# Feed-forward seams: more store buffers, earlier centring, additions on GpSimd with later statistics, a last tile stored in pieces

## The chip, the cores and the metric

The kernel runs on the 8 cores of one Trainium2 chip, one sequence of the batch per core, with no exchange between cores. The metric is the device time of the slowest core in microseconds. Each core has five engines with instruction queues of their own: PE (TensorE, matrix products), DVE (VectorE), ACT (ScalarE), POOL (GpSimd) and SP (SyncE, which here only starts transfers). Each engine works its queue in order; engines wait for one another through semaphores.

## The reference

```python
# x: (8, 2048, 2048) f32, one (2048, 2048) sequence per core
x = _layernorm(x + attn(x))      # attn: LN, Q/K/V, window of 256 plus 16 global tokens, Wo, residual
x = _layernorm(x + ffn(x))

def ffn(x):                      # HID = 5632, weights int32 0..255, zero point 128
    gate = silu((x @ (wq_gate - 128).T) * s_gate)
    up   = (x @ (wq_up - 128).T) * s_up
    return ((gate * up) @ (wq_down - 128).T) * s_down
```

## The kernel before

The work of a core goes in stages, and PE's order is the order of the program text. First come the layer norm and the attention. Then `wo_tile` makes, for each of 16 tiles of 128 rows, the output projection in four groups of 16 matmuls, adds the residual, normalises the tile (L633 to L648) and stores the result to `r2sp`; the bf16 copy is transposed into `xn2t`, which holds 8 tiles for each half `p` of the sequence. Then the feed-forward runs half by half: `gate_up(0)`, `down_a`, `gate_up(1)`, `down_b`.

`gate_up` has 44 blocks (`hb`), each with one gate and one up weight tile of 128x2048 and two column halves: four groups of 16 matmuls (L691), then Silu on ACT (L701) and the product on DVE (L705) into `hmid`. Weights come as int32 by POOL's transfers, which cast to bf16, into three buffers (`load_gu`), and DVE subtracts 128 (`center`, L672). In the program text the loads and the centring of blocks 0 and 1 stand behind all 16 output tiles.

The down projection has 44 chunks `k`: four column blocks `e4` of 512 columns, each of 11 chunks (`ck`). A chunk is one weight tile, used by eight groups of four matmuls (L738), one for each row tile `ti`, and each `ti` has its own PSUM bank for the 11 chunks. When a chunk is done, `after_chunk` queues the load of a later chunk on POOL (4 chunks ahead in the first half, 10 in the second) and the centring of chunk `k + 2` on DVE.

In `down_a`, at the end of a column block, DVE scales each bank into one of three buffers and SP stores that to `v2sp`:

```python
s = nv[0] % 3
bfree[ti] = op("dve", ... v2st[s] <- pb[ti] * sd_bc ..., t1, t_sd, t_gu[(0, NHB - 1)], s_v2s[s].tok)
t_v2s[(e4, ti)] = dma("sp", s_v2s[s], v2_dram[e4, ti], v2st[s][:, :], bfree[ti])
```

The first group of the next column block waits for `bfree[ti]`. The layer norm of this half is done later, while `gate_up(1)` runs (`ln3_load`, `ln3_tile`). In `down_b` the residual lies in SBUF (`v2bt`, one buffer for each tile), and `evac` queues three operations on DVE for each bank: the scaling into one of two buffers `silt` (L815), the addition to `v2bt` (L818) and the statistics (L821). The last column block is done tile by tile: ten chunks for one `ti`, `evac`, then `finish_tile` with bn_aggr, square root on ACT, reciprocal, normalisation (L827) and one store by SP. Chunks 33 to 43 are the last column block; chunk 33 is still done for all tiles at once, and the centrings of chunks 36 to 43 are queued after it.

Of the kernel before, what the change touches and what calls it, by code (L numbers as in the profile page):

```python
# [6 lines left out]
F32 = mybir.dt.float32  # L7
# [4 lines left out]
ALU = mybir.AluOpType  # L12
bfdt = ml_dtypes.bfloat16

D = 2048
# [14 lines left out]
KB = 1024  # L30
# [14 lines left out]
class Queues:  # L45
# [16 lines left out]
    def op(self, who, fn, *toks, inc=True):  # L62
        need = self._need(who, toks)
        sem = self.done[who] if inc else None
        if sem is not None:
            sem.n += 1
        self.q[who].append((need, fn, sem, 1))
        return (sem, sem.n) if sem is not None else None

    def dma(self, who, sem, out, in_, *toks):  # L70
        need = self._need(who, toks)
        sem.n += 16
        self.q[who].append((need, lambda e: e.dma_start(out=out, in_=in_), sem, 16))  # L73
        return (sem, sem.n)
# [18 lines left out]
def build_nc():  # L93
    nc = bass.Bass("TRN2", target_bir_lowering=False)
# [9 lines left out]
    wg_in = nc.dram_tensor("wg", [NHB, 128, D], I32, kind="ExternalInput").ap()  # L104
    wu_in = nc.dram_tensor("wu", [NHB, 128, D], I32, kind="ExternalInput").ap()
# [12 lines left out]
    def sems(name, n):  # L118
        return [Sem(nc, "%s%d" % (name, i)) for i in range(n)]
# [11 lines left out]
    s_r2s = sems("s_r2s", 2)  # L131
    s_gu = sems("s_gu", 3)
    s_wd = sems("s_wd", 10)
    s_v2s = sems("s_v2s", 3)
    s_v2l = sems("s_v2l", 2)
    s_r2l = sems("s_r2l", 2)
    s_r2b = sems("s_r2b", 8)
    s_out = sems("s_out", 2)

    Q = Queues({"pe": Sem(nc, "s_pe"), "dve": Sem(nc, "s_dve"), "act": Sem(nc, "s_act"),  # L140
                "sp": None, "pool": None})
    op, dma = Q.op, Q.dma

    from contextlib import ExitStack
# [17 lines left out]
    def at(name, cols, dt, off):  # L162
        return nc.alloc_sbuf_tensor_at(name, [128, cols], dt, offset=base + off)
# [34 lines left out]
    v1t = [at("v1t%d" % i, D, F32, WD + 8 * KB * i) for i in range(2)]  # L198
    silt = [at("silt%d" % i, 512, F32, TP + 2 * KB * i) for i in range(2)]
    sd_bc = at("sd_bct", D, F32, SD)  # L200
    v2st = [at("v2st%d" % i, 512, F32, X2 + 2 * KB * i) for i in range(3)]
    v2at = [at("v2at%d" % i, D, F32, X2 + 8 * KB * i) for i in range(2)]
    r2at = [at("r2at%d" % i, D, F32, X2 + 16 * KB + 8 * KB * i) for i in range(2)]
    v2bt = [at("v2bt%d" % i, D, F32, X2 + 8 * KB * i) for i in range(8)]
# [1 line left out]
    def stat_slot(i):  # L206
        o = i * 32
        return dict(st=smt[:, o:o + 24], ag=smt[:, o + 24:o + 26], mean=smt[:, o + 24:o + 25],
                    var=smt[:, o + 25:o + 26], sq=smt[:, o + 26:o + 27],
                    rstd=smt[:, o + 27:o + 28], blk=lambda k: smt[:, o + 6 * k:o + 6 * k + 6])  # L210
# [51 lines left out]
    bfree = {}  # L262
# [304 lines left out]
    t_attn_act = (Q.done["act"], Q.done["act"].n)  # L567


    t_aob = {}  # L570
    t_aofree = {}
    t_x = {}
# [43 lines left out]
    def wo_tile(tt):  # L616
# [35 lines left out]
            load_x(tt + 2)  # L652
        return t1

    for tt in range(NT):
        t_wo_done = wo_tile(tt)


    t_gul = {}
    t_guw = {}  # L660
    t_gu = {}
    t_h = {}
    sil_free = {}
    nsil = [0]

    def load_gu(p, hb, *toks):
        s = hb % 3
        dma("pool", s_gu[s], gut[s][0][:, :], wg_in[hb], t_attn_pe, *toks)
        t_gul[(p, hb)] = dma("pool", s_gu[s], gut[s][1][:, :], wu_in[hb])

    def center(tile, *toks):
        return op("dve", lambda e: e.tensor_scalar(tile[:, :], tile[:, :], -128.0, None,  # L672
                                                   ALU.add), *toks)

    def center_gu(p, hb):
        center(gut[hb % 3][0], t_gul[(p, hb)])
        t_guw[(p, hb)] = center(gut[hb % 3][1])

    ngrp = [0]

# [64 lines left out]
    def after_chunk(p, k, t1, tail_hook):  # L745
        t_dn[(p, k)] = t1
        n = nwd(p)
        if k + n < 4 * NCK:
            load_wd(p, k + n, t1)
        tail_hook(k)  # L750
        if k + 2 < 4 * NCK:
            center_wd(p, k + 2)
# [3 lines left out]
    nv = [0]  # L756

    def down_a(hook):
        for k in range(4 * NCK):
            e4, ck = k // NCK, k % NCK  # L760
            for ti in range(8):
                t1 = down_mm(0, k, ti, ck == 0, ck == NCK - 1, t_h[0],
                             bfree.get(ti) if ck == 0 else None)
                if ck == NCK - 1:
                    s = nv[0] % 3
                    nv[0] += 1
                    bfree[ti] = op("dve", lambda e, s=s, ti=ti, e4=e4: e.tensor_tensor(  # L767
                        v2st[s][:, :], pb[ti][:, :], sd_bc[:, e4 * 512:(e4 + 1) * 512], ALU.mult),
                        t1, t_sd, t_gu[(0, NHB - 1)], s_v2s[s].tok)
                    t_v2s[(e4, ti)] = dma("sp", s_v2s[s], v2_dram[e4, ti], v2st[s][:, :],  # L770
                                          bfree[ti])
            after_chunk(0, k, t1, hook)
# [30 lines left out]
    def down_b():  # L803
        t_res = {}
        for ti in range(8):
            t_res[ti] = dma("sp", s_r2b[ti], v2bt[ti][:, :],
                            r2_dram[(8 + ti) * 128:(9 + ti) * 128, :],
                            t_r2[8 + ti], t_gu[(1, NHB - 1)], t_lnst[6], t_lnst[7])
        t_st = {}

        def evac(e4, ti, t1):
            s = ti % 2
            vs = v2bt[ti][:, e4 * 512:(e4 + 1) * 512]
            sl = stat_slot(ti)
            bfree[ti] = op("dve", lambda e: e.tensor_tensor(  # L815
                silt[s][:, :], pb[ti][:, :], sd_bc[:, e4 * 512:(e4 + 1) * 512], ALU.mult),
                t1, sil_free.get(s))
            t2 = op("dve", lambda e: e.tensor_tensor(vs, vs, silt[s][:, :], ALU.add),  # L818
                    bfree[ti], t_res[ti])
            sil_free[s] = t2  # L820
            t_st[ti] = op("dve", lambda e: e.bn_stats(sl["blk"](e4), vs), t2)  # L821

        def finish_tile(ti):
            sl = stat_slot(ti)
            v = v2bt[ti]
            t3 = rstd_of(sl, t_st[ti])
            t4 = op("dve", lambda e: e.tensor_scalar(v[:, :], v[:, :], sl["mean"], sl["rstd"],  # L827
                                                     ALU.subtract, ALU.mult), t3)
            dma("sp", s_out[ti % 2], out_dram[(8 + ti) * 128:(9 + ti) * 128, :], v[:, :], t4)

        none = lambda k: None
        for k in range(3 * NCK + 1):
            e4, ck = k // NCK, k % NCK
            for ti in range(8):
                t1 = down_mm(1, k, ti, ck == 0, ck == NCK - 1, t_h[1],
                             bfree.get(ti) if ck == 0 else None)
                if ck == NCK - 1:
                    evac(e4, ti, t1)
            after_chunk(1, k, t1, none)
        for k in range(3 * NCK + 3, 4 * NCK):  # L840
            center_wd(1, k)
        for ti in range(8):
            for k in range(3 * NCK + 1, 4 * NCK):
                t1 = down_mm(1, k, ti, False, k == 4 * NCK - 1)
            evac(3, ti, t1)
            finish_tile(ti)

    load_gu(0, 0)
    load_gu(0, 1)
    center_gu(0, 0)  # L850
    center_gu(0, 1)

    def hook_a(hb):
        if hb == 1:
# [106 lines left out]
```

How the kernel before makes its waits and increments, by code:

```python
            def body(e, items=self.q[who]):  # L82
                for need, fn, sem, k in items:
                    for s, n in need:
                        e.wait_ge(s.h, n)
                    if fn is not None:
                        ins = fn(e)
                        if sem is not None:
                            ins.then_inc(sem.h, k)
```

## Time and profile before

| | |
|---|---|
| median of 3 runs (lowest, highest) | 3164.86 us (3164.79, 3170.51) |
| the profiled execution | 3181.17 us |
| span of its cores, first to last instruction | 3147.6 to 3179.6 us, core 3 the longest |
| PE busy, core 3 | 3006.8 us, 95% of the span |
| DVE, ACT, POOL busy | 1110.2 (35%), 608.5 (19%), 179.7 us (6%) |
| chain that ended last | PE 90%, DMA 4%, DVE 2%, ACT 2% |

The profile is that of core 3. A wait is put down to the instruction that ended last before the waiting one could start. A queue in the profile is an engine's own instruction stream; a transfer appears there when it is issued, and its landing is told by the DMA views. POOL's issue instructions of weight loads (L73, the line of the helper that records every transfer) each wait for the matmuls that free their buffer.

### The profile page before, as it was taken

How to read it: one execution, taken by the hardware profiler on the slowest of the kernel's cores; microseconds unless marked ns; L12 is line 12 of the kernel's file. 1: busy time of each engine (PE TensorE's matmuls, PEld its weight loads, DVE VectorE, ACT ScalarE, POOL GpSimd, SP SyncE). 2: the span in 40 equal slices, each digit the busy share in tenths (PEclk: the TensorE clock that was granted, in tenths of full speed). 3: DMA queues.
4: the chain of work that ended last, by engine and by line, in shares of the span. 5: the costliest groups of instructions: out<-in, count | busy, mean ns of one | idle time of the engine just before them, and what ended most of it. 6: DMA issues, size and time to landing. Idle time of an engine off the chain costs nothing.

```text
span 3179.6 us, 43200 instructions; the slowest of 8 cores (3147.6 to 3179.6 us)
## 1 busy us (share of the span) xinstructions
PE 3006.8 (95%) x16928; PEld 1536.0 (48%) x16928; DVE 1110.2 (35%) x2158; ACT 608.5 (19%) x1316; POOL 179.7 (6%) x325
## 2 busy tenths in 40 slices
PE   3899999999995999899999999999999999999998
PEld 2456665666563444344444444444444444444443
DVE  4434555555554455211121111111222223313224
ACT  2533434443443111110101010000111111100000
POOL 0000000000000000000000000001000000010000
PEclk9679999999996999999999999999999999999999
DMA  6224324321303543334443444456655555448442
GB/s 177 80 43 71 56 46 76 59 43 32 50 13 79 171 159 146 79 71 77 80 78 72 76 80 68 95 96 126 167 125 115 112 119 119 102 104 178 68 72 113
DMA packets 93512, 293.55 MB, mean 92 GB/s; under 512 B 8960, under 2 KB 33792, under 8 KB 81920
## 3 DMA queue, kind: packets, MB, share of 16 engines
q0 software_dynamic: 46224, 172.05, 32.4%
q1 hardware_dynamic: 46224, 118.50, 10.6%
q8 instruction: 138, 2.26, 0.3%
q14 instruction: 62, 0.51, 0.1%
q10 hardware_dynamic: 864, 0.23, 0.0%
HBM read 412.45 MB, written 50.33 MB: 146 GB/s over the span
## 4 chain that ended last, share of the span: by engine, by line
PE 90%; DMA 4%; DVE 2%; ACT 2%; issue 2%; ACTq 0%; DVEq 0%; POOL 0%; SPq 0%; POOLq 0%
PE pb L691 38%; PE pb L738 17%; PE pb L316 15%; PE pb L348 7%; PE pb L625 7%; PE pb L430 2%; PE pb L449 2%; DMA sutt<-suv 1%; ACT xnfmt L292 1%; PE pb L396 1%; DMA v2sp<-v2st 1%; DMA wdt<-wd 1%; DMA aobt<-aosp 1%; PE pb L600 1%; DVE v2bt L818 0%
## 5 line engine op out<-in xcount | busy, mean ns | idle before, releaser
L691 PE MATMUL pb<-xn2t,wgt 128*128 128x512 bf16 x2816 | 640.0, 381 | 10.3 <-DVE wut L672 10.3
L691 PE MATMUL pb<-xn2t,wut 128*128 128x512 bf16 x2816 | 636.5, 379 | 0.0
L316 PE MATMUL pb<-xnfmt,wqkt 128*128 128x512 bf16 x2048 | 540.1, 390 | 6.3 <-ACT qbt L324 3.3
L738 PE MATMUL pb<-wdt,hmidt 128*128 128x512 bf16 x2048 | 458.1, 385 | 28.8 <-DVE v2st L767 13.0
L705 DVE SCALAR_TENSOR_TENSOR hmidt<-pb,sutt,silt 128x512 bf16<-128x512 f32 x176 | 132.1, 751 | 901.2 <-PE pb L691 898.1
L691 PEld LDWEIGHTS pb<-xn2t,wgt 128*128 128x128 bf16 x2816 | 276.2, 98 | 345.5 <-issue 15.9
L691 PEld LDWEIGHTS pb<-xn2t,wut 128*128 128x128 bf16 x2816 | 275.6, 98 | 332.2
L701 ACT ACTIVATE silt<-pb,sgtt 128x512 f32<-128x512 f32 x176 | 120.2, 687 | 1314.2 <-PE pb L691 1314.1
L738 PEld LDWEIGHTS pb<-wdt,hmidt 128*128 128x128 bf16 x2048 | 200.8, 99 | 283.9 <-issue 52.4
L348 PE MATMUL pb<-wvt,xnfmt 128*128 128x256 bf16 x2048 | 265.5, 277 | 0.5 <-DVE vbt L360 0.5
L316 PEld LDWEIGHTS pb<-xnfmt,wqkt 128*128 128x128 bf16 x2048 | 178.4, 99 | 155.9 <-issue 38.5
L625 PE MATMUL pb<-woTt,aobt 128*128 128x512 bf16 x1024 | 225.1, 381 | 29.3 <-DMA aobt<-aosp 29.3
L412 ACT ACTIVATE smx<-pb,rsumt 128x400 f32<-128x400 f32 (+2 forms) x256 | 147.1, 574 | 443.6 <-DVE rsumt L420 441.2
L348 PEld LDWEIGHTS pb<-wvt,xnfmt 128*128 128x128 bf16 x2048 | 191.5, 99 | 29.7 <-issue 2.2
L409 DVE TENSOR_TENSOR pb<-pb,maskt 128x256 f32<-128x256 f32 (+1 forms) x256 | 106.2, 415 | 264.6 <-PE pb L398 262.6
L625 PEld LDWEIGHTS pb<-woTt,aobt 128*128 128x128 bf16 x1024 | 99.8, 98 | 147.7 <-issue 31.5
L738 PE MATMUL pb<-wdx,hmidt 128*128 128x512 bf16 x768 | 169.0, 381 | 0.3 <-DVE wdx L672 0.3
L410 DVE TENSOR_REDUCE rsumt<-pb 128x1 f32<-128x400 f32 (+2 forms) x256 | 140.8, 550 | 26.8 <-DVE pb L409 0.5
L434 ACT COPY ptt<-pb 128x512 bf16<-128x512 bf16 (+2 forms) x256 | 142.8, 558 | 4.0 <-PE pb L430 3.9
L73 POOL DMA_DIRECT2D wgt<-wg x88 | 47.3, 538 | 1502.4 <-PE pb L691 1057.1
L672 DVE TENSOR_SCALAR wdt<-wdt 128x2048 bf16<-128x2048 bf16 x64 | 43.0, 691 | 226.8 <-DMA wdt<-wd 226.8
L738 PEld LDWEIGHTS pb<-wdx,hmidt 128*128 128x128 bf16 x768 | 75.4, 98 | 92.7 <-issue 3.1
(71 smaller groups left out, 1857.2 us busy)
## 6 DMA issues: line engine op xcount, KB each, us to landing
wgt<-wg POOLq DMA_DIRECT2D x88, 512.0 KB, 5.9
wut<-wu POOLq DMA_DIRECT2D x88, 512.0 KB, 7.9
wdt<-wd POOLq DMA_DIRECT2D x64, 512.0 KB, 5.5
xt<-x SPq DMA_DIRECT2D x16, 1024.0 KB, 6.5
v1t<-x SPq DMA_DIRECT2D x16, 1024.0 KB, 5.9
r2sp<-v1t SPq DMA_DIRECT2D x16, 1024.0 KB, 3.9
wdx<-wd POOLq DMA_DIRECT2D x24, 512.0 KB, 6.0
wqkt<-wk POOLq DMA_DIRECT2D x16, 512.0 KB, 6.5
```

Of the source, the lines that this page charges most:

```text
L316: t1 = op("pe", lambda e, dc=dc: e.matmul(pb[bank][:, :], w[:, dc * 128:(dc + 1) * 128], xnfm[:, dc * T + b * 512:dc * T + (b + 1) * 512], ...
L348: t1 = op("pe", lambda e, dc=dc: e.matmul(pb[bank][:, 0:256], xnfm[:, dc * T + tt * 128:dc * T + (tt + 1) * 128], wvt[:, dc * 256:(dc + 1) ...
L409: t2 = op("dve", lambda e: e.tensor_tensor(edge, edge, mk, ALU.add), t1, t_const)
L410: t3 = op("dve", lambda e: e.tensor_reduce(r[:, 0:1], pb[bank][:, lo:SW], AX.X, ALU.max, negate=True), t2, t_exp.get(u - 3))
L412: sfree[u] = t_exp[u] = op("act", lambda e: e.activation(s[:, lo:SW], pb[bank][:, lo:SW], AF.Exp, bias=r[:, 0:1], scale=1.0, accum_out=r[: ...
L430: ins = e.transpose(trb[k][:, j * 128:(j + 1) * 128], pn[u % 3][:, j * 128:(j + 1) * 128], ident[:, :])
L434: bfree[k] = t_pt[u] = op("act", lambda e: e.copy(pt[u % 3][:, lo:512], trb[k][:, lo:512]), t_t[u], t_pv.get(units[u - 3]) if u >= 3 else ...
L625: ins = e.matmul(pb[bank][:, :], aob[b % 3][:, hc * 256 + half * 128:hc * 256 + half * 128 + 128], woT[:, (e4 * ND + hc) * 512:(e4 * ND + ...
L691: ins = e.matmul(pb[bank][:, :], w[gu][:, dc * 128:(dc + 1) * 128], xn2[p][:, dc * 1024 + tc * 512:dc * 1024 + tc * 512 + 512], start=(dc ...
L701: bfree[bg] = op("act", lambda e, bg=bg, s=s: e.activation(silt[s][:, :], pb[bg][:, :], AF.Silu, scale=sgt[:, hb:hb + 1]), tg, sil_free.ge ...
L705: bfree[bu] = sil_free[s] = op("dve", lambda e, bu=bu, s=s, hsl=hsl: e.scalar_tensor_tensor(hsl, pb[bu][:, :], sut[:, hb:hb + 1], silt[s][ ...
L738: ins = e.matmul(pb[ti][:, :], hmid[:, hb * 1024 + ti * 128:hb * 1024 + (ti + 1) * 128], wdt[k % nwd(p)][:, j * 512:(j + 1) * 512], start= ...
```

## The change

It has four parts.

- `down_a` has eight store buffers with eight semaphores in place of three.
- The gate and up loads of blocks 0 and 1 are queued ahead of the output tiles, and their centring behind tiles 10 and 11. The helper functions move up for that.
- In `down_b` the addition of the first three column blocks goes to POOL, which gets a semaphore of its own for it. The statistics leave `evac`: those of a column block are queued behind the second chunk of the next one; those of the third stand behind chunk 33. In the last column block addition and statistics stay on DVE, in the old order.
- The last tile is normalised and stored in four pieces of 512 columns, issued by SP and ACT in turn.

```diff
-    s_v2s = sems("s_v2s", 3)
+    s_v2s = sems("s_v2s", 8)
...
-                "sp": None, "pool": None})
+                "sp": None, "pool": Sem(nc, "s_pool")})
...
-    v2st = [at("v2st%d" % i, 512, F32, X2 + 2 * KB * i) for i in range(3)]
+    v2st = [at("v2st%d" % i, 512, F32, X2 + 2 * KB * i) for i in range(8)]
...
+    load_gu(0, 0)
+    load_gu(0, 1)
     for tt in range(NT):
         t_wo_done = wo_tile(tt)
+        if tt in (10, 11):
+            center_gu(0, tt - 10)
...
                 if ck == NCK - 1:
-                    s = nv[0] % 3
+                    s = nv[0] % 8
...
         t_st = {}
+        t_add = {}
 
         def evac(e4, ti, t1):
             s = ti % 2
             vs = v2bt[ti][:, e4 * 512:(e4 + 1) * 512]
-            sl = stat_slot(ti)
             bfree[ti] = op("dve", lambda e: e.tensor_tensor(
                 silt[s][:, :], pb[ti][:, :], sd_bc[:, e4 * 512:(e4 + 1) * 512], ALU.mult),
                 t1, sil_free.get(s))
-            t2 = op("dve", lambda e: e.tensor_tensor(vs, vs, silt[s][:, :], ALU.add),
-                    bfree[ti], t_res[ti])
-            sil_free[s] = t2
-            t_st[ti] = op("dve", lambda e: e.bn_stats(sl["blk"](e4), vs), t2)
+            who = "pool" if e4 < 3 else "dve"
+            t_add[ti] = sil_free[s] = op(who, lambda e: e.tensor_tensor(vs, vs, silt[s][:, :], ALU.add),
+                                         bfree[ti], t_res[ti])
+
+        def stats(e4, ti):
+            sl = stat_slot(ti)
+            t_st[ti] = op("dve", lambda e: e.bn_stats(
+                sl["blk"](e4), v2bt[ti][:, e4 * 512:(e4 + 1) * 512]), t_add[ti])
...
             t3 = rstd_of(sl, t_st[ti])
-            t4 = op("dve", lambda e: e.tensor_scalar(v[:, :], v[:, :], sl["mean"], sl["rstd"],
-                                                     ALU.subtract, ALU.mult), t3)
-            dma("sp", s_out[ti % 2], out_dram[(8 + ti) * 128:(9 + ti) * 128, :], v[:, :], t4)
+            n = 4 if ti == 7 else 1
+            w = D // n
+            for q in range(n):
+                part = v[:, q * w:(q + 1) * w]
+                t4 = op("dve", lambda e, part=part: e.tensor_scalar(
+                    part, part, sl["mean"], sl["rstd"], ALU.subtract, ALU.mult), t3)
+                dma(("sp", "act")[q % 2], s_out[(ti + q) % 2],
+                    out_dram[(8 + ti) * 128:(9 + ti) * 128, q * w:(q + 1) * w], part, t4)
...
             after_chunk(1, k, t1, none)
+            if ck == 1 and e4 > 0:
+                for ti in range(8):
+                    stats(e4 - 1, ti)
+        for ti in range(8):
+            stats(2, ti)
         for k in range(3 * NCK + 3, 4 * NCK):
             center_wd(1, k)
         for ti in range(8):
             for k in range(3 * NCK + 1, 4 * NCK):
                 t1 = down_mm(1, k, ti, False, k == 4 * NCK - 1)
             evac(3, ti, t1)
+            stats(3, ti)
             finish_tile(ti)
-
-    load_gu(0, 0)
-    load_gu(0, 1)
-    center_gu(0, 0)
-    center_gu(0, 1)
```

## Rows read from the trace of the kernel before

**Rows 1.** Waits of PE, core 3: us in total, times, longest.

```profile
PE pb L738 <- DVE v2st L767: 13.0, 5, 4.4
PE pb L691 <- DVE wut L672: 10.3, 2, 6.9
PE pb L738 <- DVE silt L815: 9.9, 12, 1.2
```

**Rows 2.** Windows, PE: stretch, its length, PE busy (instructions), granted clock, DMA share, GB/s.

```profile
2080.00:2086.00 6.00, 5.20 (x14) 0.53 0.39 78
```

**Rows 3.** Timeline of POOL in the first down projection: start, us, instruction [idle before].

```profile
1919.08 0.53 POOL L73 DMA_DIRECT2D wdt<-wd  x1 [46.67 <-PE pb L738]
...
2098.53 0.53 POOL L73 DMA_DIRECT2D wdt<-wd  x1 [6.38 <-PE pb L738]
...
2139.97 0.53 POOL L73 DMA_DIRECT2D wdt<-wd  x1 [6.38 <-PE pb L738]
...
2201.71 0.53 POOL L73 DMA_DIRECT2D wdt<-wd  x1 [6.38 <-PE pb L738]
```

**Rows 4.** Timeline where gate/up begins.

```profile
1291.53 0.69 DVE L672 TENSOR_SCALAR wgt<-wgt 128x2048 bf16<-128x2048 bf16 x1
...
1292.96 5.65 PE L691 MATMUL pb<-xn2t,wgt 128*128 128x512 bf16 x16 [6.87 <-DVE wut L672]
...
1298.45 3.62 PE L691 MATMUL pb<-xn2t,wut 128*128 128x512 bf16 x16
```

**Rows 5.** Timeline of POOL at the end of the attention.

```profile
1005.91 0.53 POOL L73 DMA_DIRECT2D wgt<-wg  x1 [142.91 <-PE pb L449]
```

**Rows 6.** Timeline of PE at two stops of the first down projection.

```profile
1996.79 13.50 PE L738 MATMUL pb<-wdt,hmidt 128*128 128x512 bf16 x54 [4.32 <-DVE v2st L767]
...
2202.88 34.69 PE L738 MATMUL pb<-wdt,hmidt 128*128 128x512 bf16 x160 [1.71 <-DVE wdt L672]
```

**Rows 7.** DMA from 1980 to 2000 us: queues (share of 16 engines), issues (landing).

```profile
q0 software_dynamic: 288, 1.05, 39.6%
q1 hardware_dynamic: 1152, 2.10, 27.6%
...
wdt<-wd POOLq DMA_DIRECT2D x2, 512.0 KB, 7.1
```

**Rows 8.** Timeline of DVE and PE in the second down projection.

```profile
2917.44 0.69 DVE L815 TENSOR_TENSOR silt<-pb,sd_bct 128x512 f32<-128x512 f32 x1 [16.86 <-PE pb L738]
2918.30 0.69 DVE L818 TENSOR_TENSOR v2bt<-v2bt,silt 128x512 f32<-128x512 f32 x1 [0.17 <-DVE silt L815]
2919.10 0.69 DVE L821 BATCH_NORM_STATS2 smt<-v2bt 128x6 f32<-128x512 f32 x1
2919.71 0.67 DVE L815 TENSOR_TENSOR silt<-pb,sd_bct 128x512 f32<-128x512 f32 x1
...
3099.86 6.76 PE L738 MATMUL pb<-wdx,hmidt 128*128 128x512 bf16 x24 [0.32 <-DVE wdx L672]
...
3174.02 1.35 DVE L827 TENSOR_SCALAR v2bt<-v2bt,smt 128x2048 f32<-128x2048 f32 x1
```

**Rows 9.** Timeline of POOL in the second down projection.

```profile
2854.78 0.53 POOL L73 DMA_DIRECT2D wdt<-wd  x1 [5.39 <-PE pb L738]
...
3088.02 0.53 POOL L73 DMA_DIRECT2D wdt<-wd  x1 [6.38 <-PE pb L738]
...
3100.08 0.95 POOL L73 DMA_DIRECT2D wdt<-wd  x1 [11.53 <-PE pb L738]
```

**Rows 10.** DMA from 3170 to 3180 us, issues: count, KB each, us to landing.

```profile
out<-v2bt SPq DMA_DIRECT2D x1, 1024.0 KB, 3.9
```

**Rows 11.** DMA from 2228 to 2241 us, issues.

```profile
v2sp<-v2st SPq DMA_DIRECT2D x8, 256.0 KB, 2.1
```

**Rows 12.** Spans of the cores: us, mean granted clock.

```profile
core 2: 3167.5 us, clock 0.970
```

**Rows 13.** Waits of PE, core 2.

```profile
PE pb L738 <- DVE v2st L767: 8.8, 3, 4.4
```

More of the change, by code:

```diff
@@ L567, in build_nc, with load_gu, center, center_gu @@
     t_attn_act = (Q.done["act"], Q.done["act"].n)
+    t_gul = {}
+    t_guw = {}
+    t_gu = {}
+    t_h = {}
+    sil_free = {}
+    nsil = [0]
+    def load_gu(p, hb, *toks):
+        s = hb % 3
+        dma("pool", s_gu[s], gut[s][0][:, :], wg_in[hb], t_attn_pe, *toks)
+        t_gul[(p, hb)] = dma("pool", s_gu[s], gut[s][1][:, :], wu_in[hb])
+    def center(tile, *toks):
+        return op("dve", lambda e: e.tensor_scalar(tile[:, :], tile[:, :], -128.0, None,
+                                                   ALU.add), *toks)
+    def center_gu(p, hb):
+        center(gut[hb % 3][0], t_gul[(p, hb)])
+        t_guw[(p, hb)] = center(gut[hb % 3][1])
     t_aob = {}
@@ L653, in wo_tile @@
         return t1
+    load_gu(0, 0)
+    load_gu(0, 1)
     for tt in range(NT):
         t_wo_done = wo_tile(tt)
[L659 to L677, printed above, removed]
+        if tt in (10, 11):
+            center_gu(0, tt - 10)
     ngrp = [0]
```

## Prediction

> **What bounds the kernel now.** I read the profile page first: TensorE (PE) is busy for 95% of the span and the chain that ended last is 90% PE, so only time in which PE stands still, or runs at its lower clock, can be won. The waits of PE then say where it stands in the feed-forward half. Three entries belong to this change: the wait for the evacuation of the first down projection (L767) 13.0 us, for the centring of gate and up weights (L672) 10.3 us, and for the evacuation of the second down projection (L815) 9.9 us [rows 1]. I then opened the timeline at each of these places, because a wait also costs what follows it: after the stop before 2080.8 us the granted clock was 0.53 over 6 us, mostly the lower level of 1.2 GHz [rows 2].
>
> For whole stalls, clock included, I use GpSimd's (POOL's) queue as a ruler: it issues one weight load per finished chunk (eight groups of four matmuls). Undisturbed, six chunks take 2139.97 - 2098.53 = 41.44 us, 6.907 each [rows 3], so a group takes 0.86 us and a matmul 0.216.
>
> **Seam 1, attention output to gate/up.** The first gate matmul begins at 1292.96 after 6.87 us of waiting for centring, which stands on VectorE (DVE) behind the last tile's normalisation and begins only at 1291.53. Its 16 matmuls then take 5.65 us, the next 16 take 3.62 [rows 4]. The diff queues the four centrings (0.69 us each) behind tiles 10 and 11, where DVE waits for PE anyway. Their loads are not earlier in effect: they waited only for attention before, too, and POOL issued them at 1005.91, with nothing of POOL's between [rows 5]. So they have landed long before tile 10, and four queue places cost nothing; without that idle DVE time they would cost 2 x 1.3 us there. Banks, xn2t and the Silu scale are ready; the load of block 2 still follows block 0 by the same distance, so that later stop stays. Gain 6.87 + (5.65 - 3.62) = 8.9 us.
>
> **Seam 2, first down projection.** With three store buffers, DVE's fourth evacuation waits for the first store, and PE's next group waits for DVE (4.32 us before 1996.79) [rows 6]. Between the ends of chunk 0 (1919.08) and chunk 38 (2201.71) lie 282.63 us; 38 x 6.907 = 262.5, so the three seams cost 20.2 us [rows 3]. With eight buffers a buffer comes back 76 us later, and each evacuation ends some 0.9 us after its group, while PE returns to that bank 6.0 us after. What is late next is the stores, which now stand in one heap beside the weight loads. In the 20 us from 1980, eight stores took 27.6% of the DMA engines (5.5 us) and two loads 39.6% (4.0 us each), a load landing after 7.1 us [rows 7]. Two chunks (13.8 us) thus hold 5.5 + 8.0 = 13.5 us of transfers; and a load has two chunks before its centring is due and one more before PE needs it, 20.7 us, so even behind all the stores (5.5 + 7.1 = 12.6 us) it is in time. I take the whole 20.2. The 1.71 us stop before 2202.88 comes from the six prefetched gate/up loads and stays [rows 6].
>
> **Seam 3, second down projection.** Now DVE does multiply, add and statistics for each tile, 2.27 us from one multiply to the next (2917.44 to 2919.71) [rows 8], against 0.86 us on PE. Chunks 0 to 32 take 3088.02 - 2854.78 = 233.24 us, 12.2 more than 32 x 6.907; the third seam takes 12.06 - 6.91 = 5.15 more [rows 9], and the 24 matmuls behind it 6.76 us where 24 x 0.216 + 0.17 = 5.35 would do [rows 8]: 1.4. Together 18.8 us.
>
> After the change DVE multiplies, POOL adds, and there are two product buffers, so multiply i waits for add i - 2. No row shows a POOL addition. From below I bound it by DVE's own add, 0.69 us, from above by DVE's present three operations, 2.27 us [rows 8]. I take 1.35, about twice DVE's add: the same operands, one behind the other. Let p be this pace, and time zero the end of tile 0's last group. Add i ends at about 0.85 + (i + 1)p, so the last multiply ends at 1.64 + 6p (0.79 for it and its hand-over). PE needs that bank at 14 x 0.86 = 12.1. At p = 1.35 it is free at 9.7; a stall begins at p = 1.74.
>
> Queued behind these waits are, on POOL, the next weight loads (at most 5 us later, ten buffers deep), and on DVE the centrings. The statistics after the second chunk have two chunks to spare. At the third seam there is less: DVE runs multiply 7 (to 9.7), two centrings (1.3, at 0.61 to 0.69 each), eight statistics (0.61 apart, 4.9, the last not before the last add at 11.65) and only then the centring of chunk 36: 9.7 + 1.3 + 4.9 + 0.7 = 16.6. PE wants it after chunk 33 and two groups, 6.05 + 6.91 + 1.73 = 14.7. That is a new stall of 1.9 us; a stop of 1.71 us was followed by 160 matmuls in 34.69 us, full speed [rows 6], so no clock on top. At p = 0.69 it vanishes; at 2.27 see the rivals.
>
> The Trainium skill (GPSIMD Engine Reference, section 3.1) speaks against the move: it puts a two-input elementwise operation at about 2.6 cycles per element, half of VectorE's speed. By 2.6 cycles at its 1.2 GHz I estimate 1.11 us for 512 columns; the last stall would be 0.5 us and the whole gain 1.4 us larger. No run here shows it yet.
>
> POOL's load issue grew from 0.53 (3088.02) to 0.95 us at 3100.08, where DVE was centring [rows 9]; so the two engines disturb each other, by 0.4 us at such a meeting, which can add that much to the last stall. The Trainium skill (SBUF — State Buffer, section "Who interferes with whom") says that a VectorE instruction in a two-port mode and a GpSimd one exclude each other for the whole instruction; the trace agrees in kind. By that rule one addition more, 1.35 us, would enter the last stall and the gain fall by as much.
>
> **Tail.** The last normalisation takes 1.35 us (3174.02) [rows 8] and its 1 MB store lands 3.9 us after issue [rows 10]. In four pieces the first store starts after about 0.4 us; the transfer itself is as long (256 KB stores alone land after 2.1 us [rows 11]). The last piece is ready no earlier than now: 1.4 + 2.1 = 3.5 from below, 0.4 + 3.9 + 0.3 = 4.6 from above, against 5.25 now. I take 0.9.
>
> **Sum.** 8.9 + 20.2 + 18.8 - 1.9 + 0.9 = 46.9 us for core 3, whose execution took 3181.17 us: 3134.3. That execution lies 16.3 above the median 3164.86. The second slowest core, at 3167.5 us [rows 12], is nearer to it; it waits 8.8 us instead of 13.0 for the store buffers [rows 13], so about 42.7 for it. I take 45 between the two: 3164.9 - 45 = **3120 us**.
>
> **Rivals.**
> *POOL is slower than 1.74 but below 4.* At p = 2.27 each seam stalls by 6p + 1.64 - 12.1 = 3.2 us, three times 9.6. At the third, the last add ends at 19.0, the centring of chunk 36 at about 22 against a need at 17.9: 4 us and some 1.5 of clock instead of 1.9. The gain falls by 13 to about 32: 3133. For it: nothing in the trace shows POOL doing arithmetic; 0.18.
> *POOL becomes the bound (other side).* From p of about 4 the three stalls (13.5 us each, 1.5 of clock) and the last one eat all 49 us of gains. At p = 5: 3 x (19.5 + 1.5) + 3 = 66 lost, 3164.9 - 48.8 + 66 = 3182. Against it: it would need six times DVE's price; 0.05.
> *The stores take the loads' place.* If loads landed a chunk late, half of seam 2 would stay: 3130. The transfer shares above leave little room for backlog (13.5 of 13.8 us), but the margin of 20.7 speaks against it; 0.08.
> *Early centring does nothing*, because something else released at 1292.9, such as the last tile's own banks: 3129. Those were last written by matmuls ended at 1286; 0.04.
> *No change at all*: 0.02, were every stall replaced. *More than forecast* (below 3112): 0.03.
>
> **Numbers.** The forecast, 3112 to 3128, has 0.60. The range 3108 to 3140 also takes in the stores, the centring and most of the slower POOL, and the few us between runs. 0.2% is 6.3 us, about what can be told from no change: faster 0.93, same 0.02, slower 0.05.
>
> **What will show it.** PE's waits for L767 gone, with equal 6.91 us steps on POOL's ruler; no wait for centring before the first gate matmul and 16 matmuls in 3.6 us there; POOL additions with a pace of 1.1 to 1.5 us; no wait for the multiply, but one of about 2 us for a centring at the third seam; a last span piece near 4.4 us. An addition above 1.74 us, loads that land after 15 us or more, or a first POOL addition with a start-up time of several us would make the forecast too low.

## The result

The changed kernel took 3121 us (3118.8, 3120.8 and 3123.4) where the kernel before took 3164.8, 3164.9 and 3170.5: means 3121.0 and 3166.7, 45.7 us less. The ratio on record is 0.985, with a 95% interval of 0.982 to 0.988 (38 to 56 us less). All times here are those of executions in which no core's clock was disturbed. The forecast was 3120 us, 45 less.

The page of the changed kernel is that of core 2, span 3119.2 us. Waits of PE in the feed-forward half (line numbers have moved: L583 is the centring, L696 gate/up, L743 the down projections):

```profile
PE pb L743 <- DVE wdt L583: 4.3, 2, 2.5
PE pb L743 <- DVE wdx L583: 2.6, 1, 2.6
PE pb L696 <- DVE wut L583: 1.4, 1, 1.4
```

Of the three entries of [rows 1] the waits for the store buffers and for the multiply are gone, and 1.4 us is left of the wait for gate/up centring, before block 2. What stands there now are stops for weights. The timeline of PE shows the seams one by one:

```profile
1268.07 3.62 PE L646 MATMUL pb<-woTt,aobt 128*128 128x512 bf16 x16
1271.53 3.62 PE L696 MATMUL pb<-xn2t,wgt 128*128 128x512 bf16 x16
...
1884.14 269.52 PE L743 MATMUL pb<-wdt,hmidt 128*128 128x512 bf16 x1248 [1.18 <-DVE hmidt L710]
2156.17 36.38 PE L743 MATMUL pb<-wdt,hmidt 128*128 128x512 bf16 x160 [2.51 <-DVE wdt L583]
...
3009.36 27.79 PE L743 MATMUL pb<-wdt,hmidt 128*128 128x512 bf16 x128
3036.98 1.89 PE L743 MATMUL pb<-wdx,hmidt 128*128 128x512 bf16 x8
3041.48 5.23 PE L743 MATMUL pb<-wdx,hmidt 128*128 128x512 bf16 x16 [2.61 <-DVE wdx L583]
```

The first gate matmuls follow the output projection without a gap and at full pace, 3.62 us where [rows 4] had 5.65. The first down projection runs 1248 matmuls, over all three seams, in one piece. The second has no stop between its first matmul, which waits 1.82 us for a weight, and the last column block; there PE waits 2.61 us for the centring of chunk 36, and on this core the 16 matmuls behind it take 5.23 instead of 3.62, at a granted clock of 0.50, the lower level, to begin with. On POOL's ruler [rows 3]:

```profile
1892.07 0.53 POOL L73 DMA_DIRECT2D wdt<-wd  x1 [46.67 <-PE pb L743]
...
2154.20 0.53 POOL L73 DMA_DIRECT2D wdt<-wd  x1 [6.38 <-PE pb L743]
```

38 chunks take 262.1 us, where 38 x 6.907 = 262.5: nothing of the 20.2 is left. Timeline of DVE and POOL at the third seam of the second down projection:

```profile
3025.14 10.30 POOL L824 TENSOR_TENSOR v2bt<-v2bt,silt 128x512 f32<-128x512 f32 x8 [0.74 <-DVE silt L820]
...
3033.26 2.73 DVE L583 TENSOR_SCALAR wdx<-wdx 128x2048 bf16<-128x2048 bf16 x2
...
3035.91 4.83 DVE L829 BATCH_NORM_STATS2 smt<-v2bt 128x6 f32<-128x512 f32 x8
```

Eight additions take 10.30 us, a pace of 1.28 (1.35 was taken). The two centrings take 2.73 us; six of the same kind take 3.70 us, 0.62 each, in a run without additions on POOL (below). The tail:

```profile
3114.19 1.91 DVE L840 TENSOR_SCALAR v2bt<-v2bt,smt 128x512 f32<-128x512 f32 x4
```

From there to the end of the span are 5.0 us, 5.6 before (3174.02 to 3179.6).

### The profile page after: what moved, and what is told of

The parts are those of the page before. It is cut to its first block, busy times and chain, and to the rows that moved or that the text cites. A ratio compares the mean times of both kernels' runs of the same rounds, so it can differ in the third digit from the quotient of the medians.

```text
span 3119.2 us, 43216 instructions; the slowest of 8 cores (3108.7 to 3119.2 us)
## 1 busy us (share of the span) xinstructions
PE 2973.5 (95%) x16928; PEld 1525.7 (49%) x16928; DVE 1098.2 (35%) x2137; ACT 606.8 (19%) x1316; POOL 213.1 (7%) x349
## 4 chain that ended last, share of the span: by engine, by line
PE 91%; DMA 4%; ACT 2%; issue 1%; DVE 1%; POOL 0%; ACTq 0%; DVEq 0%; POOLq 0%; SPq 0%
PE pb L696 39%; PE pb L743 18%; PE pb L316 14%; PE pb L646 7%; PE pb L348 7%; PE pb L449 2%; PE pb L430 2%; DMA sutt<-suv 1%; PE pb L396 1%; ACT xnfmt L292 1%; DMA wdt<-wd 1%; DMA aobt<-aosp 1%; PE pb L621 1%; PE pb L370 0%; DMA wut<-wu 0%
## 5 line engine op out<-in xcount | busy, mean ns | idle before, releaser
L696 PE MATMUL pb<-xn2t,wgt 128*128 128x512 bf16 x2816 | 636.5, 379 | 1.4 <-DVE wut L583 1.4
L696 PE MATMUL pb<-xn2t,wut 128*128 128x512 bf16 x2816 | 636.5, 379 | 0.0
L316 PE MATMUL pb<-xnfmt,wqkt 128*128 128x512 bf16 x2048 | 529.9, 384 | 6.3 <-ACT qbt L324 3.3
L743 PE MATMUL pb<-wdt,hmidt 128*128 128x512 bf16 x2048 | 446.0, 380 | 5.5 <-DVE wdt L583 4.3
L696 PEld LDWEIGHTS pb<-xn2t,wgt 128*128 128x128 bf16 x2816 | 274.8, 98 | 334.2 <-issue 1.9
L696 PEld LDWEIGHTS pb<-xn2t,wut 128*128 128x128 bf16 x2816 | 275.1, 98 | 332.7
L743 PEld LDWEIGHTS pb<-wdt,hmidt 128*128 128x128 bf16 x2048 | 200.2, 98 | 249.5 <-issue 9.1
L348 PE MATMUL pb<-wvt,xnfmt 128*128 128x256 bf16 x2048 | 258.6, 272 | 2.1 <-DMA wvt<-wv 1.6
L743 PE MATMUL pb<-wdx,hmidt 128*128 128x512 bf16 x768 | 169.3, 382 | 2.6 <-DVE wdx L583 2.6
L583 DVE TENSOR_SCALAR wdt<-wdt 128x2048 bf16<-128x2048 bf16 x64 | 45.0, 721 | 232.1 <-DMA wdt<-wd 232.1
L743 PEld LDWEIGHTS pb<-wdx,hmidt 128*128 128x128 bf16 x768 | 75.3, 98 | 94.9 <-issue 5.3
```

The lines of the kernel that those rows point to most:

```text
L316: t1 = op("pe", lambda e, dc=dc: e.matmul(pb[bank][:, :], w[:, dc * 128:(dc + 1) * 128], xnfm[:, dc * T + b * 512:dc * T + (b + 1) * 512], ...
L348: t1 = op("pe", lambda e, dc=dc: e.matmul(pb[bank][:, 0:256], xnfm[:, dc * T + tt * 128:dc * T + (tt + 1) * 128], wvt[:, dc * 256:(dc + 1) ...
L696: ins = e.matmul(pb[bank][:, :], w[gu][:, dc * 128:(dc + 1) * 128], xn2[p][:, dc * 1024 + tc * 512:dc * 1024 + tc * 512 + 512], start=(dc ...
L743: ins = e.matmul(pb[ti][:, :], hmid[:, hb * 1024 + ti * 128:hb * 1024 + (ti + 1) * 128], wdt[k % nwd(p)][:, j * 512:(j + 1) * 512], start= ...
```

## The experiments

My theory was the sum of the prediction: four independent parts, each worth the stop that it removes, and POOL's addition of use only as long as its pace stays under 1.74 us. The rivals: the parts cover one another's stops; the gain of the second down projection comes from POOL's help as such; early loads, not early centring, did the first seam. Kernels of one group ran on one chip, and each was timed against the kernel before.

### One part undone at a time

**Old evacuation.** Multiply, addition and statistics together on DVE.

```diff
-            who = "pool" if e4 < 3 else "dve"
+            who = "dve"
...
                     evac(e4, ti, t1)
+                    stats(e4, ti)
...
-            if ck == 1 and e4 > 0:
-                for ti in range(8):
-                    stats(e4 - 1, ti)
-        for ti in range(8):
-            stats(2, ti)
```

> The changed kernel with the evacuation of the second down projection as before: multiply, addition and statistics in one go on VectorE. My theory, by the sum of the prediction less the new stop as it was measured (18.8 less 2.6 and 1.6): 14.6 us above the changed kernel, 3137 us, with the waits of PE for the multiply back at about 10 us. If the parts are not independent (a part covers another's stop) it is less than 10 or more than 20.

**Three buffers.** `sems("s_v2s", 3)`, three `v2st`, `nv[0] % 3`.

> The changed kernel with three store buffers in the first down projection. My theory: the 20.2 us of the three seams come back on a core like that of the profile before, 16 on others: 3138 to 3142 us, with 9 to 13 us of waits of PE for the evacuation. If the early centring or the later order of transfers had removed part of it, less than 10.

**Late centring.**

```diff
-        if tt in (10, 11):
-            center_gu(0, tt - 10)
+    center_gu(0, 0)
+    center_gu(0, 1)
```

> The changed kernel with the four centrings of gate/up blocks 0 and 1 behind the last output tile (their loads stay early). My theory: only the queue place on VectorE counts, so the 6.87 us wait and the 2.0 us of lower clock come back, 8.9 us, 3131 us. Rival: the early queueing of the loads did it; then nothing changes.

**One store.** `n = 1` for the last tile.

> The changed kernel with the last tile normalised at once and stored by one transfer. My theory: the time from the start of the last normalisation to the end of the span is 5.6 us as before, 5.0 in four pieces: 0.6 us, below what the times can tell, to be read from the span's end. The prediction had 0.9.

Measured, as ratio to the kernel before (interval) and median time; that of the kernel before was 3165.2 us in this group:

| undone | ratio | us | above "one store" |
|---|---|---|---|
| one store | 0.9861 (0.9845 to 0.9876) | 3120.3 | |
| late centring | 0.9891 (0.9873 to 0.9908) | 3129.0 | 8.7 |
| old evacuation | 0.9907 (0.9886 to 0.9929) | 3135.3 | 15.0 |
| three buffers | 0.9926 (0.9908 to 0.9944) | 3140.3 | 20.0 |

"One store" stands for the changed kernel here, which did not run in this group; by their tails they differ by half a microsecond: with one store the last normalisation starts at 3112.67 and the span ends at 3118.2, 5.5 us. The three differences add up to 43.7 us, and 44.9 were won in this group. The intervals of neighbours in the table overlap, so a single difference is good to a few us only; the executions behind them do not overlap (3119.8 to 3121.9, 3128.2 to 3132.8, 3133.7 to 3136.9, 3139.1 to 3143.2). As far as that tells, the parts are independent. Their waits are where they were; the waits of PE of old evacuation and of three buffers, and the timeline of PE with late centring:

```profile
PE pb L743 <- DVE silt L820: 10.7, 12, 1.2
```

```profile
PE pb L743 <- DVE v2st L772: 14.4, 6, 4.9
```

```profile
1275.91 5.91 PE L696 MATMUL pb<-xn2t,wgt 128*128 128x512 bf16 x16 [6.87 <-DVE wut L583]
```

With the loads early and the centring late the 6.87 us stop is back to the hundredth: the loads' place is worth nothing.

### The additions on VectorE, the statistics late

```diff
-            who = "pool" if e4 < 3 else "dve"
+            who = "dve"
```

> The changed kernel with the additions of the second down projection back on VectorE; the later statistics stay. My theory: what counts is only that a tile's work on VectorE fits under PE's return to its bank. With multiply and addition on VectorE (1.4 to 1.6 us a tile) the eighth multiply ends at 10.6 to 11.7 us after the first tile's last group, PE needs the bank at 12.1: no stop at the first two seams, and GpSimd was not needed there. At the third seam two centrings (1.3) and eight statistics (4.9) follow the last addition at about 12.4, so the centring of chunk 36 ends at about 19.3 against a need at 14.7: a stop of 4.6 us and some 2 of clock, where the changed kernel has 2.6 and 1.6. Time about 2 to 3 us above the changed kernel, 3124 us. The two centrings there take 0.6 to 0.7 us each, not 2.73 for both. Rival: the gain comes from GpSimd taking work from VectorE: then PE waits for the multiply at all three seams again, and 10 us or more of the gain are lost, 3132 us or more.

Ratio 0.9855 (0.9836 to 0.9874), 3123.1 us where the kernel before took 3169.3. The timeline of DVE and PE:

```profile
3027.86 0.68 DVE L820 TENSOR_TENSOR silt<-pb,sd_bct 128x512 f32<-128x512 f32 x1
3028.65 0.69 DVE L824 TENSOR_TENSOR v2bt<-v2bt,silt 128x512 f32<-128x512 f32 x1
3029.26 0.68 DVE L820 TENSOR_TENSOR silt<-pb,sd_bct 128x512 f32<-128x512 f32 x1
...
3037.63 1.29 DVE L583 TENSOR_SCALAR wdx<-wdx 128x2048 bf16<-128x2048 bf16 x2
3038.83 4.84 DVE L829 BATCH_NORM_STATS2 smt<-v2bt 128x6 f32<-128x512 f32 x8
```

```profile
3044.41 1.01 PE L743 MATMUL pb<-wdx,hmidt 128*128 128x512 bf16 x2 [3.39 <-DVE wdx L583]
```

No wait for the multiply is left in this run either, so the rival falls: POOL's help was not needed, moving the statistics was enough. The other half, additions on POOL with the statistics left in their old place, was not run; whether POOL's help alone would have been enough is open. A pair of multiply and addition takes 1.40 us on DVE and fits under PE's return. At the last seam the stop is 3.39 us instead of 2.61 (4.6 were expected; DVE's pairs ended earlier than worked out). And without additions on POOL the two centrings take 1.29 us instead of 2.73: the 1.44 between them is the meeting of the two engines.

### A second addition on GpSimd

A second addition of the same size, whose result nobody uses, before the product buffer is free. The output does not depend on it.

```diff
+            if e4 < 3:
+                sil_free[s] = op("pool", lambda e: e.tensor_tensor(
+                    silt[s][:, :], silt[s][:, :], vs, ALU.add), t_add[ti])
```

> The changed kernel with a second addition on GpSimd for each tile, whose result nobody uses, before the product buffer is free: GpSimd's pace goes from 1.28 to about 2.56 us. The prediction's formula (the last multiply ends at 1.64 + 6p, PE needs its bank at 12.1) gives a stop of 4.9 us at each of the three seams, first of all at the later tiles, with 1.5 to 2 us of lower clock behind each: 18 to 22 us above the changed kernel, 3140 to 3144 us. If the pace of GpSimd matters only far higher, or if GpSimd's additions run beside each other, there is no wait for the multiply and the time stays at 3122.

Ratio 0.9939 (0.9923 to 0.9955), 3148.4 us: about 27 above the changed kernel. The timeline of PE at the first seam:

```profile
2872.18 10.52 PE L743 MATMUL pb<-wdt,hmidt 128*128 128x512 bf16 x48
2883.16 1.02 PE L743 MATMUL pb<-wdt,hmidt 128*128 128x512 bf16 x4 [0.46 <-DVE silt L820]
2885.79 1.02 PE L743 MATMUL pb<-wdt,hmidt 128*128 128x512 bf16 x4 [1.60 <-DVE silt L820]
2888.42 1.86 PE L743 MATMUL pb<-wdt,hmidt 128*128 128x512 bf16 x4 [1.61 <-DVE silt L820]
2891.05 16.49 PE L743 MATMUL pb<-wdt,hmidt 128*128 128x512 bf16 x68 [0.77 <-DVE silt L820]
2907.37 41.60 PE L743 MATMUL pb<-wdx,hmidt 128*128 128x512 bf16 x192
```

The groups come 2.63 us apart, POOL's pace, and the stops, of the last four tiles as expected, add up to 4.4 us; 4.9 were expected at a pace of 2.56. The formula is better tested by the time at which the last bank is free, because PE's slower matmuls take up part of the wait. Tile 0's last group ends at 2873.21 (2872.18 + 1.03), and tile 7's group begins at 2891.05, 17.8 us later; 1.64 + 6 x 2.63 gives 17.4. At the pace of 1.28 no stop is seen. So the turning point lies between the two measured paces, and the formula, 0.4 us off at one end, puts it near 1.7 us; 1.28 stands below it by some 0.4 us, no more.

From 2872.18 to 2907.37 are 35.2 us for 128 matmuls that need 27.6, so the seam costs 7.6 us: 4.4 of stops, 2.5 of clock (1.86 us where four matmuls take 1.02, and 16.49 us for 68 that take 14.85 at full pace; the granted clock from 2888 to 2891 us was 0.50, the lower level) and 0.7 at the four restarts, 0.17 each, the surplus that the prediction counts for every stretch of matmuls. The clock was expected at 1.5 to 2 us. The whole run is 27 us above the changed kernel where 18 to 22 were expected; the stop for the centring of chunk 36, which the expectation left out, grew as well, from 2.61 to 3.85 us.

At the third seam of this run the statistics stand beside POOL's additions. Timeline of DVE and POOL:

```profile
3061.24 4.83 DVE L832 BATCH_NORM_STATS2 smt<-v2bt 128x6 f32<-128x512 f32 x8
3062.59 1.27 POOL L827 TENSOR_TENSOR silt<-silt,v2bt 128x512 f32<-128x512 f32 x1
```

Neither is slower than alone.

### The last seam: statistics behind the centrings

```diff
-        for ti in range(8):
-            stats(2, ti)
         for k in range(3 * NCK + 3, 4 * NCK):
             center_wd(1, k)
+        for ti in range(8):
+            stats(2, ti)
```

> The changed kernel with the eight statistics of the third column block queued behind the centrings of chunks 36 to 43 in place of ahead of them. My theory: the 2.61 us stop at the third seam and the 1.6 us of lower clock behind it come from these statistics in VectorE's queue; the centring of chunk 36 would end at about 12.5 us, before the 14.7 at which PE wants it, and the statistics before the first tile's evacuation at 21.6. The stop goes, about 4 us, 3118 us. Rival: it is the meeting of centrings with GpSimd's additions that makes them late; then the stop shrinks to 1 us or so but stays, and ten centrings beside additions are slower still.

Run twice, the second time beside the changed kernel:

> The changed kernel itself, as a yardstick for the two runs beside it: 0.985 of the kernel before, some 3121 to 3123 us. The stop at the third seam of the second down projection is 2.6 us with some 1.6 of clock, the one before chunk 39 of the first 1.7 to 2.8.

> Statistics behind the centrings, beside the changed kernel on one chip. The stop at the third seam is known to go; by it the time should be 4 us lower, 0.13%, at the edge of what the times can tell. If the time is the same, the 4 us were given back in the last tiles or by other cores.

Ratios 0.9849 (0.9835 to 0.9863), and in the second group 0.9853 (0.9837 to 0.9868) beside 0.9862 (0.9846 to 0.9878) for the changed kernel; there the medians are 3118.0 and 3121.2 us, 3.2 apart, which the intervals don't separate. In the changed kernel's trace of this second group cores 4 to 7 have the stop at the third seam as expected, 2.61 to 2.63 us, and the one before chunk 39 at 0.7 to 2.8. The timeline separates the two orders, first run, third seam:

```profile
3036.98 5.16 DVE L583 TENSOR_SCALAR wdx<-wdx 128x2048 bf16<-128x2048 bf16 x6
...
3040.72 5.34 PE L743 MATMUL pb<-wdx,hmidt 128*128 128x512 bf16 x24
```

PE runs through, at full pace; on four other cores of this execution a stop of 0.2 to 1.5 us for a later weight has come in its place. The six centrings take 5.16 us instead of 3.7: the meeting is still there, and no longer decides.

### Three orders changed

Statistics as above; the load of gate/up block 2 queued ahead of block 3's; the six prefetched loads spread.

```diff
-        if hb + 3 < NHB:
+        if hb + 3 < NHB and (p, hb) != (0, 0):
             load_gu(p, hb + 3, t1)
...
             load_gu(0, 2, t_n2free[NT - 1], t_n2free[NT - 2])
+            load_gu(0, 3, t_gu[(0, 0)])
...
-        if k == 4 * NCK - 10:
-            for hb in range(3):
-                load_gu(1, hb, t_gu[(0, NHB - 1)])
+        if k in (4 * NCK - 10, 4 * NCK - 8, 4 * NCK - 6):
+            load_gu(1, (k - 4 * NCK + 10) // 2, t_gu[(0, NHB - 1)])
```

> The changed kernel with three orders changed: statistics behind the centrings as in the run before; the load of gate/up block 2 queued ahead of that of block 3; and the six prefetched gate/up loads at the end of the first down projection spread over chunks 34, 36 and 38 in place of all at 34. My theory: all three stops are waits for a queue place or for transfers in one heap. Gains: 4 us at the third seam, 2.5 us of stop and 1.7 of clock before chunk 39, 0 to 1.5 us (by core) before block 2: 7 to 9 us, 3113 to 3115 us. Rival: the transfers themselves are the limit; then the stop before chunk 39 moves to a later chunk or to the first blocks of the second half, and only the 4 us of the third seam are won, 3118 us.

Ratio 0.9828 (0.9814 to 0.9842), 3114.3 us, 6.4 below the run with the statistics alone on the same chip. Timeline of PE:

```profile
1885.59 304.05 PE L743 MATMUL pb<-wdt,hmidt 128*128 128x512 bf16 x1408 [1.18 <-DVE hmidt L710]
...
3043.73 1.02 PE L743 MATMUL pb<-wdt,hmidt 128*128 128x512 bf16 x4 [1.73 <-DVE wdt L583]
```

All 1408 matmuls of the first down projection now run in one piece, and no wait for gate/up centring is left, on any of the eight cores: those stops were heaps in a queue. But at chunk 43 there is a stop of 1.73 us on this core (0.6 to 1.7 us on five cores, none on three). I put it down to POOL, where the loads of chunks 42 and 43 wait behind the additions, and took the additions away from this kernel (`who = "dve"`). The timeline of POOL in this run bears out only half of that reading: the load of chunk 42 goes out right behind the additions, but the issue of chunk 43's waits for PE:

```profile
3034.78 0.90 POOL L73 DMA_DIRECT2D wdt<-wd  x1 [1.52 <-PE pb L743]
```

> The run with three orders changed, with the additions on VectorE as well. There a stop of 1.73 us was left in the last column block: the loads of chunks 42 and 43 stood in GpSimd's queue behind the additions. My theory: without additions on GpSimd these loads go out at once and centrings and additions no longer meet; the centring of chunk 36 ends at 14.2 us after the first tile's last group (eight pairs at 1.40, 12.4, two centrings 1.2, one more 0.6), before the 14.7 at which PE wants it. No stop is left in the second down projection but the first: 1 to 3 us less than with three orders changed, 3111 to 3113 us, 8 to 11 below the changed kernel. Rival: GpSimd's help is worth something at the last seam: the centrings come too late by 1 us or more, and the late statistics hold up the first tile's evacuation; the time stays at 3115 or rises.

Ratio 0.9837 (0.9823 to 0.9851), 3112.8 us beside 3121.2 for the changed kernel. The time is as expected, the reason is not: the stop stayed, 1.60 us here and 1.6 to 1.9 on all eight cores, so a place behind the additions is not what makes it. Timeline of POOL, DVE and PE:

```profile
3030.04 3.70 DVE L583 TENSOR_SCALAR wdx<-wdx 128x2048 bf16<-128x2048 bf16 x6
...
3032.24 3.42 POOL L73 DMA_DIRECT2D wdt<-wd  x1 [6.38 <-PE pb L743]
3033.65 1.89 DVE L583 TENSOR_SCALAR wdt<-wdt 128x2048 bf16<-128x2048 bf16 x3
...
3041.07 1.02 PE L743 MATMUL pb<-wdt,hmidt 128*128 128x512 bf16 x4 [1.60 <-DVE wdt L583]
```

POOL begins to issue that load in time, but the issue takes 3.42 us, until DVE's centrings in a row are over. So a gap was put among them, two of the statistics behind the centring of chunk 37:

```diff
-        for k in range(3 * NCK + 3, 4 * NCK):
+        for k in range(3 * NCK + 3, 3 * NCK + 5):
             center_wd(1, k)
-        for ti in range(8):
+        for ti in range(2):
+            stats(2, ti)
+        for k in range(3 * NCK + 5, 4 * NCK):
+            center_wd(1, k)
+        for ti in range(2, 8):
             stats(2, ti)
```

> The run with three orders changed and no addition on GpSimd, with two of the eight statistics put between the centrings of chunks 37 and 38. In the run without it GpSimd's issue of the load of chunk 43 took 3.42 us in place of 0.53, beside nine centrings in a row on VectorE, and PE stopped 1.60 us for that weight. My theory: centrings hold GpSimd's issue back and statistics do not; the issue falls into the gap of 1.2 us and takes 0.5 to 1.1 us, the weight lands 2.3 us or so earlier, and the stop of 1.60 goes. Time 1 to 2 us lower, not to be told from the times, only from the rows. Rival: the issue is slow for another reason, such as two loads in flight; then it stays above 2 us and so does the stop.

The timelines of POOL, DVE and PE at the same place:

```profile
3029.22 2.49 DVE L583 TENSOR_SCALAR wdx<-wdx 128x2048 bf16<-128x2048 bf16 x4
3031.42 0.53 POOL L73 DMA_DIRECT2D wdt<-wd  x1 [6.38 <-PE pb L743]
3031.63 1.28 DVE L829 BATCH_NORM_STATS2 smt<-v2bt 128x6 f32<-128x512 f32 x2
...
3039.35 5.34 PE L743 MATMUL pb<-wdx,hmidt 128*128 128x512 bf16 x24
3044.53 3.62 PE L743 MATMUL pb<-wdt,hmidt 128*128 128x512 bf16 x16
3047.99 5.34 PE L743 MATMUL pb<-wdx,hmidt 128*128 128x512 bf16 x24
```

In both runs the issue begins 2.20 us after the first of these centrings; here the statistics follow 0.21 us later, and it takes 0.53 us again. PE passes chunk 43 without a stop, 16 matmuls in 3.62. All eight cores agree: 3.42 to 3.43 us and a stop without the gap, 0.53 us and none with it. That the row of centrings holds the issue back here is shown; why as long as 3.42 us is not, for in the kernel before an issue beside a row of nine took 0.95 us ([rows 9]). Ratio 0.9822 (0.9804 to 0.984); the executions took 3109.3 to 3111.4 us. It is the best version, some 11 us below the changed kernel on another chip. Its interval overlaps those of the two kernels before it, so that the last stop is gone is shown by the row, and that the time fell with it is not.

## Why the prediction was right

The sum of the forecast held because its parts are independent, as far as the runs tell, and each was near: 43.7 us for the three parts undone one by one, and about 0.6 us of tail, make 44.3; 45.7 were measured, with an interval of 38 to 56. That the forecast of 45 lies within 1 us of it is partly luck. Each term came out a little lower than forecast, 2.6 us together, and the choice of 45 between two cores took 1.9 of that back.

It was right to take the 45 from the median and not from the page. In the traces core 3's first gate matmul could have begun at 1286.09 before and begins at 1266.07 after, 20 us earlier, and this is no gain of the change: its granted clock from 80 to 160 us was 0.69 before and 0.83 after, in a stretch that the change leaves alone.

**Seam 1.** Forecast 8.9, measured 8.7. Both terms were there: the wait of 6.87 us and the slow 16 matmuls behind it. That the loads' earlier place gives nothing held too: early loads with late centring left the whole stop.

**Seam 2.** Forecast 20.2, measured 20.0. The ruler showed it in the changed kernel as the prediction said, 262.1 us for 38 chunks. The heap of stores stayed hidden, as the margin of 20.7 us in the working had it. The DMA view of the changed kernel from 1950 to 1970 us (count, size, median us to landing) counts as many stores as [rows 7]:

```profile
v2sp<-v2st SPq DMA_DIRECT2D x8, 256.0 KB, 7.8
wdt<-wd POOLq DMA_DIRECT2D x3, 512.0 KB, 7.9
```

A load lands after 7.9 us (the median of three) instead of 7.1, far below 20.7; the rival of displaced loads falls.

**Seam 3.** Forecast 18.8 - 1.9 = 16.9, measured 15.0. POOL's pace, the one number that no row showed, was taken as 1.35 from DVE's 0.69 and measured 1.28; the first two seams have no stop, as the 1.74 us turning point had it. From the Trainium skill (GPSIMD Engine Reference, section 3.1) the prediction had worked out an estimate of 1.11; the runs show more, 1.86 times DVE's own addition, near the half speed that the section gives.

The term that was mis-sized is the new stall at the third seam: 1.9 us with no clock behind it in the forecast, 2.61 us and 1.6 of clock (5.23 - 3.62) in the trace of core 2; 18.8 less these is 14.6, near the 15.0. Two errors lie in it. First, I priced a meeting of DVE and POOL at 0.4 us, from the one row of a load issue. A meeting of DVE's centrings with additions costs about one addition: 2.73 us for two against 1.29 without them, 1.44 more, where an addition is 1.28. The Trainium skill (SBUF — State Buffer, section "Who interferes with whom") says that a VectorE instruction in a two-port mode and a GpSimd one exclude each other for the whole instruction. The 1.44 us agree with it; in which mode the centrings run, no row shows. DVE's last multiply ended earlier than worked out, which took part of this back. Second, I took from a stop of 1.71 us, which left the clock alone, that one of this size costs no clock. On core 2 stops of 2.51 and 2.61 us were both followed by matmuls at the lower level: 36.38 us for 160 after the first, where [rows 6] have 34.69. But the length of the stop does not decide it. Timeline of PE on core 7 in the same execution, at the same two places:

```profile
2157.20 34.69 PE L743 MATMUL pb<-wdt,hmidt 128*128 128x512 bf16 x160 [3.17 <-DVE wdt L583]
...
3040.85 3.61 PE L743 MATMUL pb<-wdx,hmidt 128*128 128x512 bf16 x16 [2.63 <-DVE wdx L583]
```

Both are full pace, at a granted clock of 1.00. Behind the stop at the third seam, 2.60 to 2.63 us on every core, five of the eight cores lost nothing, and three lost 1.6 to 1.7 us. So "no clock on top" was true of most cores and not of the slowest; what decides between them, no run shows. With the statistics behind the centrings the stall and its clock are gone, and PE runs through; of the time, 3.2 us lie between the medians, which the intervals don't separate.

**The stop before chunk 39** was to stay as it was, 1.71 us. It grew to 2.51 with 1.7 of clock on the profiled core. It comes from the heap of six prefetched loads: spread, the first down projection runs in one piece, on all eight cores of each of the three kernels that have them spread. Its size differs by core: none on two cores and 1.2 to 3.5 us on the others before, 0.9 to 3.6 us on all eight after. That another core was profiled (core 3 before, core 2 after) does not explain the growth, for core 3 itself went from 1.71 to 2.81 us. Why it grew was not settled.

**Tail.** Forecast 0.9 us, measured about 0.6 from the normalisation to the end, 5.0 against 5.6. The four pieces of the normalisation take 1.91 us where one took 1.35, 0.56 more; I had counted 1.4 for them. The piece was forecast at 4.4 us and came out at 5.0, because it had been 5.6 before and not 5.25, and because the gain is smaller. The run with one store did not take longer than the changed kernel, so in the time of the whole kernel the part doesn't show.

**The rivals.** POOL slower than 1.74: with two additions for each product, 2.63 us, the last bank is free 17.8 us after tile 0's last group where 1.64 + 6p gives 17.4, and the clock adds 2.5 at the first seam where I had allowed 1.5. So the rival would have been right in kind, had POOL been that slow. That POOL was needed for the gain, which the prediction took for granted by putting its addition into the sum, is what fell: with the additions on DVE and only the statistics moved the kernel takes 3123.1 us. The pace of POOL, on which the working spent most care, decided nothing as long as it stayed under the turning point. What held PE up was the three operations in a row, 2.27 us; two in a row, 1.40, are already under the turning point.

## What to carry to other kernels

On an engine that hands buffers back, first move away what nobody needs soon, here the statistics: that was worth the 15 us here, and the help of a second engine nothing that could be measured in the time. Where a queue holds both patient work and work that the bottleneck waits for, put the second ahead, and spread a heap of prefetches over several chunks. A regular event, here one load issue per chunk, is a ruler by which a stop and the lower clock behind it are priced together. Where one core shows a lower clock behind a stop, look at the other cores of the same execution before taking its length for the cause.

## What the runs showed of the hardware

- A load issue on POOL takes 0.53 us, and 3.42 us when it begins beside nine centrings of DVE in a row; two statistics put between the centrings bring it back to 0.53. So it is on all eight cores of both runs. Beside a row of nine in the kernel before it took 0.95 us ([rows 9]), so the length of the row alone does not fix the time.
- Two centrings of 128x2048 bf16 take 2.73 us beside POOL's additions, 1.29 without them. Additions do not slow DVE's statistics: in the run with a second addition eight take 4.83 us, the first half of them beside additions on POOL, and 4.84 us with none on POOL.
- A stop of TensorE of about the same length is followed by the lower clock on one core and not on another. In the profiled execution of the changed kernel the stop of 2.61 us at the third seam left core 2 at a granted clock of 0.50 (16 matmuls in 5.23 us), and one of 2.63 left core 7 at 1.00 (3.61 us). Before chunk 39 stops of 2.51 and 2.59 us cost cores 2 and 1 1.7 us of clock each, stops of 2.81 and 3.17 us cost cores 3 and 7 nothing.
- A 128x512 f32 addition on POOL comes every 1.28 us, 0.69 us on DVE.
